# Turning the two-byte halves by transposing transfers, and a table written in six parts

## The chip, the cores and the metric

The kernel runs on one core of one Trainium2 chip. The metric is the device time of one execution in microseconds (us), the median of three runs. One further execution was profiled; all rows below come from it.

## The reference

A layer of cross attention and a routed feed-forward layer, 128 batches of 64 tokens with 128 features, all float32:

```
a  = softmax(log(clip(relu(emb(boxes) @ Wg), 1e-6)) + (LN(x) Wq)(ctx Wk)^T / 8)   # 16 heads of 64
x  = x + (a @ (ctx Wv)) Wo                                                        # plus biases
s  = sigmoid(LN(x) @ gate_w + bias); two best of 8 experts, weights divided by their sum
y  = 0.1 * sum_k w_k * (gelu(LN(x) up_k) down_k)  +  0.1 * (gelu(LN(x) up_s) down_s)  # k: 2 of 8, s: shared
out = x + y / (max|y| + 1e-6)
```

The factor 0.1 cancels nearly in the last line. The products are made with operands split into a high and a low two-byte (bf16) half: three products of halves stand for one of float32.

## The kernel before

Four stages follow each other. The **attention loop** takes 64 tiles of 128 tokens (two batches each). The **middle stage** takes the same tokens as 16 groups of 512: it normalises them, chooses the experts, scatters each token's row (its two halves, and a number) to two places in a DRAM buffer, and computes the shared expert. The **routed stage** computes 72 units of 256 scattered rows; the **last stage** gathers and adds. Each engine has its own instruction stream, written out by hand; they meet in semaphores only. `body(t, u, ...)` of each engine is tile t of the attention loop with u = t % 2.

*Attention loop, per tile t.* TensorE (PE) computes the scores of t (L719), turns the normalised x of tile t+1 (`x_turn`, L667, two turns of 128x128 bf16) and its gate features (`feature_turn`, L673), turns the probabilities of t-1 (`turn_probs`, L746, eight turns in two halves; each half waits for GpSimd's scaling L303 of those probabilities), maps ctx and then x of t+1 to keys and queries (`map_keys`, L689 to L691, 24 products from `ctxT_parts`, then 24 from `xT_parts`), then the gates of t (L730, L736), the output of t-1 (L759) and the values of t (L705). VectorE (DVE) takes row maxima (L509), subtracts them (L515), copies the mapped keys out (L403), multiplies by the gates (L530), sums (L532), inverts (L536). In odd tiles it also makes `fractions` of the box features (L361 to L365) between L403 and L530, in even ones `clip` (L353) at the end. GpSimd (POOL) normalises x of t+2 and splits it (`norm_x`, L275 to L288), scales the probabilities by the inverse sums (L303) and splits ctx. ScalarE (ACT) copies the turned x and features from PSUM (L584, L585), the turned probabilities (L592), the values (L597), and makes the exponentials (L630). SyncE (SP) issues the loads: after the gates of tile t-2 are done it loads the gate sides of t (four transfers, L242), the residual x (L245), and x and ctx of t+2 (L204, L205).

*Before the loop* the key sides of the gates are built in SBUF, SP stores them to DRAM (L233, three transfers of 1600 KB), waits for that, and only then issues the loads of the loop.

*Middle stage.* Groups are routed in chunks that begin at groups 0, 1, 2, 4, 8 and 12. For each group ACT normalises (L1315), makes the high half (L1320), PE turns the float32 rows (L1401), ACT copies the turned rows (L1330), PE computes the logits (L1413). DVE makes the low half of the rows (`rows_low`, L1126). From the turned float32 rows ACT also makes the high half of the turned rows (L1333) and DVE the low half (`turned_low`, L1122). Those two halves are the shared expert's input (`m_xT_parts`). DVE's `choice(k)` (L1143 on) chooses the experts of a chunk. Between groups 4 to 7 DVE also takes the statistics of the later groups (L1093, L1100). GpSimd only issues the 128 scatters (L1069). The shared expert's groups are `shared(c)`: per group four times up product (L1441 to L1443), GELU on ACT (L1352, for even columns also L1356), the split on DVE (`hidden_parts`, L1189, L1193), down product (L1453 to L1455) two columns later, and DVE's `result` (L1200) for the group before. After `shared(7)` DVE computes the whole table of units (`table`, L1213 to L1232, 18 small instructions on one partition, each waiting for the one before).

## Time and profile before

| | |
|---|---|
| median of three runs | 1227.01 us (1226.24 to 1228.99) |
| the profiled execution's own time | 1225.69 us |
| its span, first to last instruction | 1224.0 us |
| busy share of the span | PE 87%, DVE 81%, ACT 68%, POOL 56% |
| attention loop at its pace (200 to 600 us) | PE busy 398 of 400 us, DVE 359, ACT 303, POOL 225; clock 1.00 |
| middle stage, 740 to 900 us | PE busy 95 of 160 us, DVE 114, ACT 113, POOL 109; clock 0.5 to 1.0 |

The clock is the granted TensorE clock as a share of 2.4 GHz; 0.5 is 1.2 GHz. "Busy" of PE counts modelled, overlapping matmuls, so the pace is better read from the starts of neighbouring instructions. A bracket behind a row of the timeline is the idle time just before it and what ended it.

### The profile page before, as it was taken

Reading aid. Unit: us, or ns where it says so; the run is one execution under the profiler, and the core shown is the slowest. Engines: PE = TensorE matmul, PEld = TensorE weight load, DVE = VectorE, ACT = ScalarE, POOL = GpSimd, SP = SyncE. Lnnn points to the kernel's source line nnn. Section 1 sums busy time; section 2 is a strip of 40 time slices with the busy share of each in tenths; the row PEclk is TensorE's granted clock in tenths of the full one; section 3 lists DMA queues with packets and bytes.
Section 4 is the critical chain, followed back from the end, with each engine's and each line's share of the span. In section 5 each row is a group of like instructions: output and inputs, shape, how many; then the busy total and the mean of one; then the engine's idle time right before and its main releaser. Section 6 shows DMA issues by size and latency. Waiting matters only on the chain. (4 is left out here: it accounts for less than half of the span.)

```text
span 1224.0 us, 49828 instructions
## 1 busy us (share of the span) xinstructions
PE 1060.2 (87%) x18020; PEld 856.1 (70%) x18039; DVE 990.8 (81%) x1818; ACT 826.3 (68%) x1514; POOL 686.1 (56%) x964
## 2 busy tenths in 40 slices
PE   2379999999999999999999994566678899999868
PEld 2258788788878787888888773444456788899723
DVE  6668889998888889899888877847677588888737
ACT  5567777777777777777777756777746455555456
POOL 3445555555555555555555532777773477777700
PEclk9689999999999999999999997578889899999979
DMA  3321111111111111111111105211140344444257
GB/s 110 163 47 38 27 35 31 35 31 32 30 32 34 31 35 28 35 31 35 30 32 32 29 13 165 71 51 49 51 85 28 69 93 91 95 89 94 61 178 234
DMA packets 144470, 75.92 MB, mean 62 GB/s; under 512 B 73486, under 2 KB 138001, under 8 KB 144020
## 3 DMA queue, kind: packets, MB, share of 16 engines
q1 hardware_dynamic: 135700, 58.18, 19.3%
q0 software_dynamic: 8704, 16.87, 4.5%
q8 instruction: 40, 0.66, 0.2%
q14 instruction: 26, 0.21, 0.1%
HBM read 38.33 MB, written 28.26 MB: 54 GB/s over the span
## 5 line engine op out<-in xcount | busy, mean ns | idle before, releaser
L303 POOL TENSOR_TENSOR logits<-logits,inverse_sums 128x512 f32<-128x512 f32 x128 | 136.3, 1086 | 183.2 <-DVE inverse_sums L536 183.2
L597 ACT ACTIVATE mapped_values<-ring_psum 128x512 f32<-128x512 f32 x256 | 152.9, 597 | 105.6 <-PE ring_psum L705 96.1
L881 POOL DMA_INDIRECT results_dram<-e_y,e_numbers x144 | 156.9, 1090 | 76.4 <-issue 42.3
L897 ACT ACTIVATE e_hidden<-e_up_psum,up_biases 128x256 f32<-128x256 f32 x288 | 113.1, 475 | 98.8 <-PE e_up_psum L926 92.9
L705 PE MATMUL ring_psum<-value_map_parts,ctxT_parts 128*64 128x512 bf16 x1536 | 178.3, 382 | 0.0
L403 DVE TENSOR_TENSOR keys_and_queries<-ring_psum,bias_cols 128x512 f32<-128x512 f32 x256 | 166.7, 684 | 8.5 <-PE ring_psum L691 8.5
L1069 POOL DMA_INDIRECT slots_dram<-m_rows,rows_to_fill x128 | 133.5, 1043 | 51.9 <-issue 37.5
L705 PEld LDWEIGHTS ring_psum<-value_map_parts,ctxT_parts 128*64 128x64 bf16 x1536 | 89.6, 111 | 65.0 <-issue 2.0
L509 DVE TENSOR_REDUCE row_maximum<-scores_and_gates_psum 128x8 f32<-128x512 f32 x128 | 82.4, 686 | 54.6 <-PE scores_and_gates_psum L719 54.6
L759 PE MATMUL out_psum<-mapped_values,probs_turned_sb 128*64 128x128 f32 x2048 | 125.9, 276 | 0.7 <-ACT probs_turned_sb L592 0.7
L759 PEld LDWEIGHTS out_psum<-mapped_values,probs_turned_sb 128*64 128x64 f32 x2048 | 110.5, 137 | 11.7 <-issue 10.8
L938 PE MATMUL e_down_psum<-expert_parts,e_hidden_parts 128*128 x1728 | 108.2, 219 | 1.6 <-DVE e_y L855 1.6
L938 PEld LDWEIGHTS e_down_psum<-expert_parts,e_hidden_parts 128*128 128x128 bf16 x1728 | 102.4, 98 | 3.6 <-issue 2.0
L689 PE MATMUL ring_psum<-xT_parts,key_query_weight_parts 128*128 128x128 bf16 x512 | 90.7, 221 | 10.2 <-DVE keys_and_queries L403 7.2
L924 PE MATMUL e_up_psum<-e_T,expert_parts 128*128 128x256 bf16 x288 | 79.4, 276 | 16.7 <-DMA e_T<-slots_dram 10.1
L689 PE MATMUL ring_psum<-ctxT_parts,key_query_weight_parts 128*128 128x128 bf16 x512 | 90.3, 221 | 2.7
L690 PE MATMUL ring_psum<-xT_parts,key_query_weight_parts 128*128 128x128 bf16 x512 | 90.8, 221 | 0.0
L691 PE MATMUL ring_psum<-xT_parts,key_query_weight_parts 128*128 128x128 bf16 x512 | 90.7, 221 | 0.0
L868 DVE TENSOR_TENSOR e_hidden_parts<-e_hidden,e_hidden_parts 128x1024 bf16<-128x1024 f32 x72 | 88.2, 1225 | 2.5
L690 PE MATMUL ring_psum<-ctxT_parts,key_query_weight_parts 128*128 128x128 bf16 x512 | 90.0, 220 | 0.0
L691 PE MATMUL ring_psum<-ctxT_parts,key_query_weight_parts 128*128 128x128 bf16 x512 | 89.9, 220 | 0.0
L719 PEld LDWEIGHTS scores_and_gates_psum<-keys_and_queries 64*64 64x64 f32 x4096 | 65.6, 134 | 27.0 <-issue 27.0
(226 smaller groups left out, 2962.2 us busy)
## 6 DMA issues: line engine op xcount, KB each, us to landing
c_results<-results_dram SPq DMA_DIRECT2D x16, 512.0 KB, 4.9
gate_sides_tile<-gate_sides_dram SPq DMA_DIRECT2D x256, 18.8 KB, 1.7
x_tile<-in_x SPq DMA_DIRECT2D x64, 64.0 KB, 1.8
ctxT_tile<-in_ctxT SPq DMA_DIRECT2D x64, 64.0 KB, 2.0
key_centres<-key_table_dram SPq DMA_DIRECT2D x64, 64.0 KB, 4.0
x_again<-in_x SPq DMA_DIRECT2D x64, 64.0 KB, 1.8
out<-c_out SPq DMA_DIRECT2D x16, 256.0 KB, 3.6
gate_sides_dram<-x_sb SPq DMA_DIRECT2D x2, 1600.0 KB, 7.0
```

The lines of the kernel that those rows point to most:

```text
L303: pool.tensor_tensor(z[:, u, heads, :], z[:, u, heads, :], inv[:, u, heads].unsqueeze(2).to_broadcast([P, HP, S]), ALU.mult).then_inc(p_s, 1)
L403: dve.tensor_tensor(kp[:, heads, :], ring[(n + 2) % 3][:, :, :], biases[:, heads].unsqueeze(2).to_broadcast([P, HK, P]), ALU.add).then_inc ...
L597: act.activation(vp[:, n // 2, n % 2 * K4:(n % 2 + 1) * K4, :], ring[n % 3][:, :, :], ACT.Copy).then_inc(ve_s, 1)
L689: pe.matmul(out, amap[:, 0, cols], of[:, u, 0, :], start=True, stop=False)
L690: pe.matmul(out, amap[:, 0, cols], of[:, u, 1, :], start=False, stop=False)
L691: mm = pe.matmul(out, amap[:, 1, cols], of[:, u, 0, :], start=False, stop=True)
L705: mm = pe.matmul(out, cT[:, u, cpart, toks], bmap[:, bpart, e * HP * P + n % 2 * BANK:e * HP * P + (n % 2 + 1) * BANK], start=(k == 0), st ...
L759: mm = pe.matmul(AO[toks, :], pT[:, j, toks], vp[:, b, j, :], start=(j == 0), stop=(j == HP - 1))
L881: pool.indirect_dma_start(results, bass.IndirectOffsetOnAxis(idn[:, q, k:k + 1], 0), y[:, q, k, :], None, bounds_check=2 * T * P - 1, oob_ ...
L897: ins = act.activation(hid[:, u, j, :], ph[:, u, j, :], ACT.Gelu, bias=w["up_bias"][:, bass.ds(e, 1), j:j + 1].rearrange("p e j -> p (e j)"))
L938: mm = pe.matmul(pd[:, k, 0:P], hidp[:, q % 4, n, j, toks], weights, start=(j == 0 and n == 0 and weights is hi), stop=(j == FB - 1 and we ...
L1069: pool.indirect_dma_start(slots, bass.IndirectOffsetOnAxis(dest[:, k, c * Q + q:c * Q + q + 1], 0), row[:, c % R, q, k, :], None).then_inc ...
```

## The change

1. *Attention loop.* The two turns of the split x leave PE (`x_turn`), and the copy of their result leaves ACT. SP issues one transposing transfer per tile instead, from `x_parts` in SBUF to `xT_parts` in SBUF (`turn_x`), after it waited for GpSimd's split of x (`xl_s`) and for the keys of tile t-2 (`kc_s`). For tiles 0 and 1 it stands ahead of the stores of the gate sides, for all others behind the loads of the tile's gate sides. The 24 products from `xT_parts` wait for the transfer's semaphore. GpSimd's copy of the identity to bf16 goes.
2. *Middle stage.* The turned halves are made by 64 transposing transfers of SP, four for each group, from the group's rows, after both halves of the rows are there. ACT's L1333 and DVE's L1122 go. The first up product of a group waits for its four transfers; ACT waits for them too before it writes over the group's rows.
3. *Table of units.* The 18 instructions are divided in six functions of 5, 3, 2, 2, 4 and 2 instructions, which stand behind `shared(8)` to `shared(13)`.

The core of the diff:

```diff
@@ -203,6 +203,14 @@
             def load_inputs(t, u):
                 sp.dma_start(xt[:, u, :], d["x"][at(t, P), :]).then_inc(x_ld[u], 16)
                 sp.dma_start(ct[:, u, :], d["ctxT"][:, at(t, P)]).then_inc(c_ld[u], 16)
+
+            def turn_x(t, u):
+                sp.wait_ge(xl_s, t + 1)
+                hold(sp, w["held_sp"])
+                if not early(t, 2):
+                    sp.wait_ge(kc_s, K4 * (t - 1))
+                    hold(sp, w["held_sp"])
+                sp.dma_start_transpose(xT[:, u, :, :], xs[:, u, :, :].rearrange("p k n -> p (k n)")).then_inc(xt_ld[u], 16)
...
@@ -224,6 +232,8 @@
             sp.dma_start(kron[:, :], d["kron"]).then_inc(cld, 16)
             sp.wait_ge(dif_s, 1)
             load_keys(1)
+            for t in range(2):
+                turn_x(t, t)
             sp.wait_ge(part_s, 5)
             sp.wait_ge(bias_s, 8)
             sp.wait_ge(one_s, 3)
@@ -241,6 +251,7 @@
                 for g in range(NB):
                     sp.dma_start(gs[g * 32:g * 32 + 15, u, :, :], qk[at(t, 2), :, g, :].rearrange("b r n -> r b n")).then_inc(f_ld[u], 16)
                 if not early(t, 2):
+                    turn_x(t, u)
...
@@ -277,7 +288,7 @@
                 pool.tensor_tensor(rs[:, u, :], var[:, u, :], w["minus_half"][:, :], ALU.pow).then_inc(rstd, 1)
                 pool.wait_ge(rstd, 2 * t + 2)
                 if not early(t, 2):
-                    pool.wait_ge(xT_s, t - 1)
+                    pool.wait_ge(xt_ld[u], 16 * i)
                 hold(pool, w["held_pool"])
                 pool.tensor_scalar(xn[:, u, :], xt[:, u, :], mv[:, u, 0:1], rs[:, u, :],
                                    ALU.subtract, ALU.mult).then_inc(xn_s, 1)
...
@@ -325,11 +336,8 @@
                                  bpart[:, k, :].unsqueeze(1).unsqueeze(3).to_broadcast([P, NB, H, 16])).then_inc(bias_s, 1)
             weigh(2)
             weigh(3)
-            pool.wait_ge(ident_ld, 16)
-            pool.tensor_copy(identb[:, :], w["ident"][:, :]).then_inc(cst, 1)
-            pool.wait_ge(cst, 4)
             for t in range(2):
-                norm_x(t, t)
+                norm_x(t, t, 0)
...
@@ -581,7 +589,6 @@
 
             def turned_out(t, u):
                 act.wait_ge(fT_s, t + 1)
-                act.activation(xT[:, u, :, :], XT, ACT.Copy).then_inc(xe_s, 1)
                 act.activation(fts[:, u, :, :], FT, ACT.Copy).then_inc(fe_s, 1)
 
             def probs_out(t):
@@ -657,23 +664,17 @@
                     mm = pe.matmul(maps[:, n * P:(n + 1) * P], wv[rows(r), j, :], wo[rows(r), j, :], start=True, stop=True)
             mm.then_inc(folded, 1)
 
-            def x_turn(t, u):
-                pe.wait_ge(xl_s, t + 1)
+            def feature_turn(t, u, j):
+                pe.wait_ge(cos_s, j + 1)
                 if not early(t, 1):
                     pe.wait_ge(fe_s, t)
                 if not early(t, 3):
                     pe.wait_ge(x2_s, t - 2)
-                for k in range(2):
-                    mm = pe.transpose(XT[:, k, :], xs[:, u, k, :], identb[:, :])
-                mm.then_inc(xT_s, 1)
-
-            def feature_turn(t, u, j):
-                pe.wait_ge(cos_s, j + 1)
                 for b in range(2):
                     mm = pe.transpose(FT[:, b, :], feat[:, u, b].rearrange("p g s c m -> p (g s c m)"), w["ident"][:, :])
                 mm.then_inc(fT_s, 1)
 
-            def map_keys(t, u, first):
+            def map_keys(t, u, i, first):
                 pe.wait_ge(c_s, t + 1)
                 for n in range(K4):
                     if n == 3:
@@ -681,7 +682,7 @@
                     elif n > 0 and not first:
                         pe.wait_ge(pe_s, 2 * (t - 2) + n)
                     if n == 2:
-                        pe.wait_ge(xe_s, t + 1)
+                        pe.wait_ge(xt_ld[u], 16 * (i + 1))
                     of = cT if n < 2 else xT
                     for k in range(HK):
                         out = ring[(n + 2) % 3][:, k, :]
...
@@ -1049,6 +1049,13 @@
                 load_expert(e)
             sp.dma_start(num[:, :], d["unit_numbers"].unsqueeze(0)).then_inc(tab_ld, 16)
             sp.dma_start(bases[:, :], d["bases"].unsqueeze(0)).then_inc(tab_ld, 16)
+            for c in range(C):
+                sp.wait_ge(rh_s, c + 1)
+                sp.wait_ge(rl_s, c + 1)
+                if c >= RX:
+                    sp.wait_ge(up_s, (c - RX + 1) * FB)
+                for q in range(Q):
+                    sp.dma_start_transpose(xnT[:, c % RX, :, q * P:(q + 1) * P], row[:, c % R, q, 0, 0:P].bitcast(BF16)).then_inc(xn_ld[c % RX], 16)
             sp.wait_ge(pad_s, 2)
             sp.wait_ge(tab_s, 1)
             for e in range(E):
...
@@ -1116,10 +1123,6 @@
                 if c >= R:
                     dve.wait_ge(sent[c % R], 16 * 2 * Q * (c // R))
                 dve.tensor_copy(row[:, c % R, :, :, P].bitcast(I32), group(ids, c)).then_inc(id_s, 1)
-
-            def turned_low(c):
-                dve.wait_ge(xh_s, c + 1)
-                dve.tensor_tensor(xnT[:, c % RX, 1, :], ps[:, c % 2, :], xnT[:, c % RX, 0, :], ALU.subtract).then_inc(xl_s, 1)
 
             def rows_low(c):
                 dve.wait_ge(rh_s, c + 1)
...
@@ -1298,8 +1307,18 @@
             expert_low(E)
             for c in range(C):
                 shared(c)
-                if c == 7:
-                    table()
+                if c == 8:
+                    table_uses()
+                elif c == 9:
+                    table_sums()
+                elif c == 10:
+                    table_experts()
+                elif c == 11:
+                    table_ahead()
+                elif c == 12:
+                    table_starts()
+                elif c == 13:
+                    table_numbers()
             result(C - 1)
 
         @block.scalar
...
@@ -1316,6 +1335,7 @@
                 ins.then_inc(rn_s, 1)
                 if c >= R:
                     act.wait_ge(sent[c % R], 16 * 2 * Q * (c // R))
+                    act.wait_ge(xn_ld[(c - R) % RX], 16 * Q * ((c - R) // RX + 1))
                 act.wait_ge(rn_s, c + 1)
                 act.activation(row_part(c, 0), normed[:, c % NR, :, :], ACT.Copy).then_inc(rh_s, 1)
 
@@ -1328,9 +1348,6 @@
                 if c >= 2:
                     act.wait_ge(lg_s, c - 1)
                 act.activation(xT[:, c % 2, :], ps[:, c % 2, :], ACT.Copy).then_inc(xe_s, 1)
-                if c >= RX:
-                    act.wait_ge(up_s, (c - RX + 1) * FB)
-                act.activation(xnT[:, c % RX, 0, :], ps[:, c % 2, :], ACT.Copy).then_inc(xh_s, 1)
                 rows_again(c)
 
             def expert_high(e):
...
@@ -1396,7 +1413,6 @@
                 pe.wait_ge(rn_s, c + 1)
                 if c >= 2:
                     pe.wait_ge(xe_s, c - 1)
-                    pe.wait_ge(xl_s, c - 1)
                 for q in range(Q):
                     mm = pe.transpose(ps[:, c % 2, q * P:(q + 1) * P], normed[:, c % NR, q, :], w["ident"][:, :])
                 mm.then_inc(xT_s, 1)
@@ -1431,7 +1447,7 @@
                 cols = slice(j * P, (j + 1) * P)
                 hi, lo = w["experts"][:, 0, E, cols], w["experts"][:, 1, E, cols]
                 if j == 0:
-                    pe.wait_ge(xl_s, c + 1)
+                    pe.wait_ge(xn_ld[c % RX], 16 * Q * (c // RX + 1))
                 if c == 0 and j == 0:
                     pe.wait_ge(low_s, split_number(E))
                 if i >= 2 and j % 2 == 0:...
```

`table()` becomes `table_uses` (5 instructions), `table_sums` (3), `table_experts` (2), `table_ahead` (2), `table_starts` (4) and `table_numbers` (2), with the same instructions in the same order.

How the instructions stand, at the three places that matter. SyncE ahead of the attention loop, before:

```order
L200 DMA key_centres<-key_table_dram 64x2x128 x2
L233 DMA gate_sides_dram<-x_sb 128x6400 x2
L233 DMA gate_sides_dram<-gate_sides_third 128x6400
L200 DMA key_centres<-key_table_dram 64x2x128 x2
L242 DMA gate_sides_tile<-gate_sides_dram 15x2x320 x4
L245 DMA x_again<-in_x 128x128
L204 DMA x_tile<-in_x 128x128
```

The same place after the change, and the loads of tile 2 behind it:

```order
L200 DMA key_centres<-key_table_dram 64x2x128 x2
L213 DMA_TRANSPOSE xT_parts<-x_parts 128x2x128 x2
L243 DMA gate_sides_dram<-x_sb 128x6400 x2
L243 DMA gate_sides_dram<-gate_sides_third 128x6400
...
L252 DMA gate_sides_tile<-gate_sides_dram 15x2x320 x4
L213 DMA_TRANSPOSE xT_parts<-x_parts 128x2x128
L256 DMA x_again<-in_x 128x128
```

The two transposing transfers of tiles 0 and 1 stand ahead of the stores; in a tile of the loop the transfer stands between the gate sides and the residual.

TensorE at the start of a tile of the attention loop, before (scores, turn of x, turn of the features, turn of the probabilities):

```order
L719 MATMUL scores_and_gates_psum<-keys_and_queries 64x64 x32
L667 MATMUL out_psum<-identity_bf,x_parts 128x128 x2
L673 MATMUL out_psum<-identity_sb,features_sb 128x128 x2
L746 MATMUL ring_psum<-identity_sb,logits 128x128 x8
```

And after:

```order
L720 MATMUL scores_and_gates_psum<-keys_and_queries 64x64 x32
L674 MATMUL out_psum<-identity_sb,features_sb 128x128 x2
L747 MATMUL ring_psum<-identity_sb,logits 128x128 x8
```

The turn of x is gone between the scores and the turn of the probabilities; nothing else moves in the tile.

VectorE around the table, after the change (before, all 18 table rows stood in one piece behind the result of `shared(7)`):

```order
L1203 TENSOR_TENSOR shared_results<-s_down_psum,down_biases 128x512
L1224 CAST table_used<-table_int 1x8
L1225 TENSOR_SCALAR table_row_of<-table_used 1x8
L1226 SCALAR_TENSOR_TENSOR table_units_through<-table_used,table_row_of 1x8
L1196 TENSOR_TENSOR s_hidden_parts<-s_hidden,s_hidden_parts 128x512
L1192 CAST s_hidden_parts<-s_hidden 128x512
L1196 TENSOR_TENSOR s_hidden_parts<-s_hidden,s_hidden_parts 128x512 x2
L1192 CAST s_hidden_parts<-s_hidden 128x512
L1196 TENSOR_TENSOR s_hidden_parts<-s_hidden,s_hidden_parts 128x512
L1203 TENSOR_TENSOR shared_results<-s_down_psum,down_biases 128x512
L1229 TENSOR_TENSOR table_past<-table_tile_numbers,table_units_through 1x576
L1231 TENSOR_REDUCE table_expert<-table_past 1x72
```

Each part now stands between a group's result and the next group's first split.

## Rows read from the trace of the kernel before

**Rows 1.** Timeline of TensorE, an even and an odd tile (start us, us, engine, line)
```profile
402.44 1.16 PE L719 MATMUL scores_and_gates_psum<-keys_and_queries 64*64 64x64 f32 x64
...
413.23 1.16 PE L719 MATMUL scores_and_gates_psum<-keys_and_queries 64*64 64x64 f32 x64
414.33 0.29 PE L667 MATMUL out_psum<-identity_bf,x_parts 128*128 128x128 bf16 x2
414.45 0.39 PE L673 MATMUL out_psum<-identity_sb,features_sb 128*128 128x128 f32 x2
...
416.89 0.22 PE L689 MATMUL ring_psum<-xT_parts,key_query_weight_parts 128*128 128x128 bf16 x1
...
423.54 1.16 PE L719 MATMUL scores_and_gates_psum<-keys_and_queries 64*64 64x64 f32 x64
...
424.98 1.28 PE L746 MATMUL ring_psum<-identity_sb,logits 128*128 128x128 f32 x8
```

**Rows 2.** Timeline of VectorE in the odd tile
```profile
414.00 1.29 DVE L509 TENSOR_REDUCE row_maximum<-scores_and_gates_psum 128x8 f32<-128x512 f32 x2 [0.85 <-PE scores_and_gates_psum L719]
...
423.16 0.25 DVE L536 RECIPROCAL inverse_sums<-exp_sums 128x16 f32<-128x16 f32 x1
```

**Rows 3.** Timeline of GpSimd behind it
```profile
423.50 2.05 POOL L303 TENSOR_TENSOR logits<-logits,inverse_sums 128x512 f32<-128x512 f32 x2 [3.16 <-DVE inverse_sums L536]
```

**Rows 4.** Timeline of SyncE's queue, the gate sides of an even tile
```profile
409.08 2.05 SPq L242 DMA_DIRECT2D gate_sides_tile<-gate_sides_dram  x4
```

**Rows 5.** Timeline, first transposing transfer of the routed stage, SyncE's queue
```profile
949.16 1.32 SPq L835 DMA_TRANSPOSE e_T<-slots_dram  x1
```

**Rows 6.** Timeline of TensorE, who waits for that transfer
```profile
951.96 0.39 PE L924 MATMUL e_up_psum<-e_T,expert_parts 128*128 128x256 bf16 x1 [5.90 <-DMA e_T<-slots_dram]
```

**Rows 7.** Timeline of SyncE's queue ahead of the loop
```profile
47.74 0.83 SPq L233 DMA_DIRECT2D gate_sides_dram<-x_sb  x2
...
61.24 0.81 SPq L242 DMA_DIRECT2D gate_sides_tile<-gate_sides_dram  x2
```

**Rows 8.** Timeline of GpSimd ahead of the loop, x of tile 1
```profile
49.94 0.43 POOL L288 TENSOR_TENSOR x_parts<-x_norm,x_parts 128x128 bf16<-128x128 f32 x1
```

**Rows 9.** Timeline of VectorE, first statistics inside the loop
```profile
66.48 0.29 DVE L392 BATCH_NORM_STATS2 bn<-x_tile 128x6 f32<-128x128 f32 x1 [6.51 <-DMA x_tile<-in_x]
```

**Rows 10.** Timeline of VectorE, groups 4 to 7 of the middle stage
```profile
779.83 0.69 DVE L1122 TENSOR_TENSOR m_xT_parts<-m_turn_psum,m_xT_parts 128x512 bf16<-128x512 f32 x1 [0.79 <-ACT m_xT_parts L1333]
...
790.42 0.23 DVE L1143 TENSOR_TENSOR d_z<-m_logits_psum,gate_bias 128x128 f32<-128x128 f32 x1
```

**Rows 11.** Timeline of TensorE, the logits of groups 6 and 7
```profile
783.05 3.58 PE L1413 MATMUL m_logits_psum<-gate_weights,m_xT 128*128 128x8 f32 x16
```

**Rows 12.** Timeline of VectorE, the table of units
```profile
895.44 0.15 DVE L1213 CAST table_first_free<-d_base 1x8 int32<-1x8 f32 x1
...
896.98 0.74 DVE L1222 TENSOR_TENSOR table_past<-table_tile_numbers,table_units_through 1x576 f32<-1x576 f32 x1
```

**Rows 13.** Timeline of TensorE behind the table
```profile
902.38 0.29 PE L1453 MATMUL s_down_psum<-expert_parts,s_hidden_parts 128*128 128x128 bf16 x1 [5.46 <-DVE s_hidden_parts L1193]
```

**Rows 14.** Timeline of ScalarE, first GELU of groups 8 and 9
```profile
894.32 0.69 ACT L1352 ACTIVATE s_hidden<-s_up_psum,up_biases 128x512 f32<-128x512 f32 x1 [0.63 <-PE s_up_psum L1443]
...
907.71 0.69 ACT L1352 ACTIVATE s_hidden<-s_up_psum,up_biases 128x512 f32<-128x512 f32 x1 [1.87 <-PE s_up_psum L1443]
```

**Rows 15.** Windows (us, busy of PE, PEld, DVE, ACT, POOL; PEclk, DMA, GB/s)
```profile
902.00:907.00 5.00, 4.40 (x28) 3.27 (x30) 3.13 (x7) 1.95 (x3) 4.09 (x4) 0.50 0.69 137
```

**Rows 16.** Timeline of VectorE, first split of groups 14 and 15
```profile
935.43 0.69 DVE L1193 TENSOR_TENSOR s_hidden_parts<-s_hidden,s_hidden_parts 128x512 bf16<-128x512 f32 x1 [0.21 <-ACT s_hidden_parts L1356]
...
940.70 0.69 DVE L1193 TENSOR_TENSOR s_hidden_parts<-s_hidden,s_hidden_parts 128x512 bf16<-128x512 f32 x1 [0.21 <-ACT s_hidden_parts L1356]
```

**Rows 17.** Timeline of TensorE, first down products of group 15
```profile
941.76 0.22 PE L1453 MATMUL s_down_psum<-expert_parts,s_hidden_parts 128*128 128x128 bf16 x1
```

**Rows 18.** Timeline of GpSimd, the last scatter
```profile
931.02 1.06 POOL L1069 DMA_INDIRECT slots_dram<-m_rows,rows_to_fill  x1 [0.30 <-issue]
```

53 lines of the change are left out of this document (27 added, 26 removed).

## The prediction

> **What bounds the kernel now.** I read the windows first: in the attention loop TensorE is busy nearly all the time, which invites the thought that every product taken away shortens it. So I went to the timeline. An even tile starts its scores at 402.44 us, the odd one at 413.23, the next even one at 423.54 [rows 1]: 10.79 us for the even tile and 10.31 for the odd one, though TensorE has the same products in both. The half microsecond more is a wait inside the turn of the probabilities of the even tile, 1.28 us from 424.98 on [rows 1]. It waits for GpSimd's scaling, which runs from 423.50 to 425.55 [rows 3], and that waits for VectorE's inverse sums at 423.16 + 0.25 = 423.41. VectorE starts the odd tile at 414.00, after the scores, and its timeline shows no idle time from there to 423.41 [rows 2]. So in each pair one chain sets the pace: scores of the odd tile, 9.4 us of VectorE without a break, 2.05 us of GpSimd, second half of the turned probabilities in the even tile. TensorE's other work lies beside this chain as long as it is done before 425.55.
>
> Ahead of the loop the bound is a transfer: SyncE issues the stores of the gate sides at 47.74, they have landed at 61.24, and only then come the loads of the loop [rows 7]; VectorE's first statistics in the loop wait for one of them until 66.48, with 6.51 us idle [rows 9], and its copies of the mapped keys, which TensorE needs, stand behind that. In the middle stage the bound changes: VectorE in groups 4 to 7 up to the choice at 790.42 [rows 10], and after group 8 TensorE, whose products follow each other without a gap at 5.27 us per group (the first splits of two groups stand at 935.43 and 940.70 [rows 16]). GpSimd's last scatter starts at 931.02 and takes 1.06 [rows 18]; the routed stage issues its first transposing transfer at 949.16 [rows 5]. The scatters are not the bound, but not far from it.
>
> **The change part by part.** *Turns of x in the loop.* Removed from TensorE: from the turn of x to the next instruction 414.45 - 414.33 = 0.12 us per tile [rows 1]. Both turns of a pair lie inside the chain above: one follows the odd tile's scores, the other stands in the even tile ahead of the turned probabilities. TensorE will reach them 0.24 us earlier and find GpSimd's second half at the same time, since neither VectorE's nor GpSimd's part of the chain gets shorter. What is late next is the same wait, 0.24 us longer. From there to the next odd scores no turn of x is left to save. ACT's copy of the turned x goes as well, but VectorE's 9.4 us have no gap that an earlier ACT could close. I cost the loop at 0, with ends -8 (all 64 turns count in full, 64 x 0.12 = 7.7) and 0.
>
> Added to the loop: one transposing transfer per tile on SyncE. It stands behind the gate sides, whose four issues run from 409.08 to 411.13 [rows 4]. The split x it waits for is there by then (GpSimd normalises two tiles ahead). No row shows a transposing transfer out of SBUF. The nearest is the one of the routed stage, 256 rows out of DRAM: 1.32 us of issue, and the product that waits for it starts 951.96 - 949.16 = 2.80 us after the issue began [rows 5, 6]. Issued by 411.6 (0.5 for its two waits, my estimate), it would have landed at 414.4; the first product from the turned x starts at 416.89 [rows 1]. So 2.5 us are to spare, and the residual and the x loads behind it on SyncE are not waited for until a tile later. Between half and one and a half times 2.80 it costs nothing; above 5.3 us from issue to use it costs what is over, in 32 pairs. I take 0.
>
> On these turns the page "VectorE: DVE Perf Modes" of the Trainium skill, section "The three transpose paths", speaks against the change: it gives 390 ns for a 128x128 bf16 turn on TensorE and 1309 ns by the DMA crossbar, and its rules say to use TensorE where PSUM will do as destination. By its figures the loop would lose 64 x 2 x 0.39 = 50 us of TensorE work, an estimate which the trace refutes, since two turns hold the next instruction back by 0.12 us; two crossbar turns of 1.3 us would still be hidden.
>
> *Ahead of the loop.* The transfers of tiles 0 and 1 are put before the stores of the gate sides, and SyncE waits in order. The split x of tile 1 is ready at 49.94 + 0.43 = 50.37 [rows 8]. Then the transfer's issue (0.6 to 1.3, for half the rows of the known one [rows 5]) and the stores, at 51.3 instead of 47.74 [rows 7]: 3.6 us. GpSimd drops a copy of the identity ahead of x, worth 0.3 to 0.5, so I take +3.3, with ends +1.2 (the issue alone, if GpSimd gets x through while VectorE is idle) and +4.5. All of it reaches the loop, because everything behind the stores waits for them.
>
> *Turned halves in the middle stage.* VectorE drops 0.69 us per group, ACT about as much. Where does it count? In groups 4 to 7 VectorE works without a break but for waits on just this ACT copy: 4 x 0.69 + 0.79 [rows 10] = 3.5, less a little overlap: -3.4. The logits of the last two groups, 3.58 us of TensorE from 783.05 on [rows 11], end at 786.6 and would be the next bound, just ahead of the new choice at 787.0; ends -2.4 and -3.5. In groups 0 to 3 the choice waits for the logits and in groups 8 to 15 the halves stand in front of a wait for GELU: 0. The 64 new transfers queue on SyncE, 1.3 us each at worst [rows 5], 5.2 us per group. Those of group 0 can go when its rows are there, and TensorE reads them only after the choice of groups 4 to 7 at 790.42 [rows 10]; from then on a group of the shared expert takes 5.27 us or more. I cost them at nothing.
>
> *The table.* It stands on VectorE from 895.44; TensorE goes on at 902.38 after 5.46 us idle, one split (0.69) behind it [rows 12, 13], so the table takes 6.2 us. The clock then is 0.50, 1.2 GHz, from 902 to 907 [rows 15]. First GELU of group 8 at 894.32, of group 9 at 907.71 [rows 14]: 13.39 instead of 5.27, so the table costs 8.1 us. Spread, its parts take (eight short steps in 896.98 - 895.44 = 1.54, so 0.19 each, the four long ones 0.74 and a little more [rows 12]) 0.96, 0.58, 1.55, 1.55, 1.0 and 0.55. Each stands before a group's first split, where VectorE has 0.21 us idle, and that split ends at 940.70 + 0.69 = 941.39, 0.37 before TensorE uses it at 941.76 [rows 16, 17]. So 0.58 of each part is free, the rest is a gap of TensorE: 0.4 + 0 + 1.0 + 1.0 + 0.4 + 0 = 2.8. The part is worth -8.1 + 2.8 = -5.3; ends -8.1 (all hidden) and -2.
>
> Sum: 0 + 3.3 - 3.4 - 5.3 = -5.4 us on the profiled execution's 1225.69 us, 1220.3. The runs' median is 1.3 us higher; on it I forecast 1221.6, with 1217.5 to 1225.5 as this case's own range.
>
> **The rivals.** *TensorE's time counts in full.* If TensorE and not the chain through VectorE and GpSimd set the pace, the loop would give 7.7 us more: 1213.9. For it: TensorE is busy 99% of the loop. Against it: the half microsecond of wait in each even tile.
>
> *The transposing transfers land late.* Place: the even tile's x is wanted 5.3 us after its transfer can be issued. If an SBUF to SBUF turn takes longer from issue to landing, TensorE waits in the middle of the key products, and the chain with it, 32 times the excess; 1 us over makes 1221.6 + 32 = 1254, and the kernel is slower than before from an excess of 0.25 us on. For it: no row shows this kind of transfer, and the four loads of the gate sides stand ahead of it. Against it: 2.80 us in the routed stage, where the DMA engines have more to do.
>
> *The table's parts cost as much as the table.* The gaps of about 1 us in four groups running could take the clock to 1.2 GHz, as the gap of 5.46 us did; then this part gives nothing and the time is 1226.9. Against it: those gaps would be a fifth of 5.46 us, with full columns of products between them.
>
> *The scatters become the bound.* After the gains the shared expert ends 8.7 us sooner, 940.5 on the old scale; the last scatter is out at 932.1, with some 5 us for landing and the stage's end (my estimate) 937. If the new transfers slow the scatters by over 0.03 us each, GpSimd ends the stage and takes back up to 3 us: 1224.5.
>
> **How the numbers follow.** The forecast 0.52, TensorE in full 0.12, late transfers 0.11, costly parts 0.13, scatters 0.12. This kernel's measurement tells about 0.2%, 2.5 us, from no change: faster means below 1224.6, slower above 1229.5. Faster: 0.45 of the forecast, 0.12, 0.06 of the scatters and 0.02 of the costly parts: 0.65. Slower: all late transfers and 0.07 of the others at the ends of their terms (the stores +4.5, little from the table): 0.18. Within: 0.17. The range from 1213 to 1230 leaves out most of the late transfers and some of the fast end.
>
> **What would show it.** Right: pairs of tiles still take 21.1 us, with the even tile's turned probabilities 0.24 us longer; the stores of the gate sides issued at 50 to 52 us; the choice of groups 4 to 7 3.4 us nearer to the end of group 3; groups 8 to 13 of the shared expert at 5.3 to 6.3 us each, none at 13. Wrong: pairs of 20.9 us or less, a wait of TensorE's products from the turned x for a transfer, or a clock of 0.5 between groups 8 and 14.

## The result, and the profile after

The changed kernel takes 1215.64 us (median of 4 runs, 1215.32 to 1218.23) where the kernel before takes 1226.62 (4 runs beside them, 1225.43 to 1228.99): 11.0 us less, a ratio of 0.9903 with a 95% interval of 0.9886 to 0.992. The forecast was 1221.6. The time lies below this case's own range, 1217.5 to 1225.5, and inside the wider one, 1213 to 1230. The gain is twice the one forecast, and the profile shows that one term of the sum carries the difference.

The starts of TensorE's scores give the pace of the attention loop. First two of the kernel before, that of tile 1, with which the steady part of the loop begins, and that of the last tile:

```profile
75.62 1.16 PE L719 MATMUL scores_and_gates_psum<-keys_and_queries 64*64 64x64 f32 x64
...
729.24 1.16 PE L719 MATMUL scores_and_gates_psum<-keys_and_queries 64*64 64x64 f32 x64
```

Then the timeline of the changed kernel: SyncE, VectorE and TensorE ahead of the loop, and TensorE in an even, an odd and an even tile (the scores are L720, the turned probabilities L747) and at the end of the loop:

```profile
44.84 6.14 SPq L213 DMA_TRANSPOSE xT_parts<-x_parts  x2
51.18 0.90 SPq L243 DMA_DIRECT2D gate_sides_dram<-x_sb  x2
...
66.18 1.71 SPq L252 DMA_DIRECT2D gate_sides_tile<-gate_sides_dram  x4
...
70.28 0.29 DVE L400 BATCH_NORM_STATS2 bn<-x_tile 128x6 f32<-128x128 f32 x1 [12.98 <-DMA x_tile<-in_x]
...
79.09 1.16 PE L720 MATMUL scores_and_gates_psum<-keys_and_queries 64*64 64x64 f32 x64
...
402.82 1.16 PE L720 MATMUL scores_and_gates_psum<-keys_and_queries 64*64 64x64 f32 x64
...
413.50 1.16 PE L720 MATMUL scores_and_gates_psum<-keys_and_queries 64*64 64x64 f32 x64
...
423.72 1.16 PE L720 MATMUL scores_and_gates_psum<-keys_and_queries 64*64 64x64 f32 x64
...
425.08 1.23 PE L747 MATMUL ring_psum<-identity_sb,logits 128*128 128x128 f32 x8
...
726.55 1.16 PE L720 MATMUL scores_and_gates_psum<-keys_and_queries 64*64 64x64 f32 x64
```

Tile 1 starts 3.5 us later (79.09 against 75.62): the stores of the gate sides are issued at 51.18 instead of 47.74 [rows 7], the first loads of the loop at 66.18 instead of 61.24. From there to the last tile it is 647.5 us instead of 653.6: 6.2 us less over 31 pairs, 0.20 us per pair (20.90 instead of 21.10 [rows 1]). The even tile takes 10.68 instead of 10.79 us, the odd one 10.22 instead of 10.31.

In the middle stage the choice of groups 4 to 7 is read off VectorE's `d_z`, and the table off the results of groups 7 to 13 (L1203); behind each of those of groups 7 to 12 one part of the table stands. Then come the last result, GpSimd's last scatter and the first transfer of the routed stage:

```profile
784.17 0.23 DVE L1146 TENSOR_TENSOR d_z<-m_logits_psum,gate_bias 128x128 f32<-128x128 f32 x1
...
896.48 0.68 DVE L1203 TENSOR_TENSOR shared_results<-s_down_psum,down_biases 128x512 f32<-128x512 f32 x1
...
902.13 0.68 DVE L1203 TENSOR_TENSOR shared_results<-s_down_psum,down_biases 128x512 f32<-128x512 f32 x1
...
907.78 0.68 DVE L1203 TENSOR_TENSOR shared_results<-s_down_psum,down_biases 128x512 f32<-128x512 f32 x1
908.38 0.80 DVE L1229 TENSOR_TENSOR table_past<-table_tile_numbers,table_units_through 1x576 f32<-1x576 f32 x1
909.22 0.74 DVE L1231 TENSOR_REDUCE table_expert<-table_past 1x72 f32<-1x576 f32 x1
...
914.06 0.68 DVE L1203 TENSOR_TENSOR shared_results<-s_down_psum,down_biases 128x512 f32<-128x512 f32 x1
...
931.19 0.68 DVE L1203 TENSOR_TENSOR shared_results<-s_down_psum,down_biases 128x512 f32<-128x512 f32 x1
...
937.48 0.69 DVE L1203 TENSOR_TENSOR shared_results<-s_down_psum,down_biases 128x512 f32<-128x512 f32 x1 [0.34 <-PE s_down_psum L1471]
...
927.66 1.14 POOL L1076 DMA_INDIRECT slots_dram<-m_rows,rows_to_fill  x1 [0.30 <-issue]
...
940.64 1.29 SPq L834 DMA_TRANSPOSE e_T<-slots_dram  x1
```

From the last scores to the choice it is 784.17 - 726.55 = 57.6 us instead of 790.42 - 729.24 = 61.2 [rows 10]: 3.6 less. The results of groups 7 to 13 follow each other in 5.65, 5.65, 6.28, 6.21, 5.65 and 5.27 us; the sum is 3.1 us over six times the 5.27 of a group without a part. The routed stage begins at 940.64 instead of 949.16 [rows 5], 8.5 us sooner; from its first to its last transfer it takes the same 200 us, and the stages at the end give back 1.0.

Of the profiled executions, that of before is 0.9 us under its median and that of after (1218.23) 2.6 us over its own, so the traces show 7.5 us and the medians 11.0. The windows (us, busy time of PE, PEld, DVE, ACT, POOL, then the granted clock, DMA share, GB/s) show one place where this execution of the changed kernel was unlucky. First the changed kernel, then the one before, in the same microseconds. They lie around the shared expert's groups 3 and 4; the changed kernel is about 6 us further there (result of group 3 at 859.4 against 865.4):

```profile
852.60:862.90 10.30, 8.87 (x46) 6.55 (x48) 4.92 (x8) 8.04 (x17) 8.17 (x8) 0.50 0.40 96
...
883.40:941.30 57.90, 49.46 (x554) 35.15 (x560) 46.91 (x90) 35.13 (x54) 35.02 (x33) 1.00 0.24 61
```

```profile
852.60:862.90 10.30, 6.39 (x54) 5.09 (x53) 5.66 (x11) 8.95 (x19) 8.03 (x8) 0.85 0.16 51
```

The clock was 0.50, 1.2 GHz, for all of these 10.3 us instead of a part of them, and from the result of group 3 to that of group 5 it took 2.4 us more than before. The second row of the changed kernel says what matters for the change: from 883.4 to 941.3, where the table was, the clock is 1.00 throughout.

### The profile page after: what moved, and what is told of

Same layout as the page of the kernel before. It is cut to its first block and busy times, and to the rows that moved or that the text cites. A ratio compares the mean times of both kernels' runs of the same rounds, so it can differ in the third digit from the quotient of the medians.

```text
span 1216.5 us, 49800 instructions
## 1 busy us (share of the span) xinstructions
PE 1058.7 (87%) x17892; PEld 854.0 (70%) x17911; DVE 972.3 (80%) x1802; ACT 808.3 (66%) x1434; POOL 695.3 (57%) x963
## 5 line engine op out<-in xcount | busy, mean ns | idle before, releaser
L538 DVE SCALAR_TENSOR_TENSOR logits<-scores_and_gates_psum,logits 128x1024 f32<-128x1024 f32 x64 | 78.3, 1224 | 9.0 <-PE scores_and_gates_psum L737 5.5
```

## Experiments

All times are medians beside runs of the kernel before on the same chip, whose medians were 1227.32 (e1 to e4), 1227.81 (e5 to e8), 1227.44 (e9 to e11) and 1227.43 (e12, f1, f2); the changed kernel's 1215.64 stood beside 1226.62. A run is therefore compared with the changed kernel by what each is under the kernel before beside it; the changed one is 11.0 under. "The pair" is the median distance of the scores of two odd tiles, between 240 and 660 us of the trace.

**The three parts alone.** The kernel before with one part of the change each.

```diff
 e1:  table() behind group 7  ->  its six parts behind groups 8 to 13
 e2:  x_turn and ACT's copy   ->  turn_x, ahead of the loop and in it
 e3:  L1122, L1333            ->  64 transposing transfers
```

> Only the table of units is spread over groups 8 to 13; the turns in the attention loop and in the middle stage are those of the kernel before. Theory (each part is worth what its own stretch shows, and the parts add): 8.1 us go with the table's gap and low clock, 2.8 to 3.1 come back in the parts, so -5 us; no clock of 0.5 between the results of groups 6 and 14. Rival (the scatters end the stage as soon as it is shorter): GpSimd's last scatter here is where it was in the kernel before, 931.0, and with some 5 us for landing the stage can't end before 937; it would end at 942, so that no part is lost: also -5, but a wait for the scatters would show after the last result. Rival (the parts cost as much as the table): 0.

> Only the turns of x in the attention loop go by transposing transfer (with the two transfers ahead of the loop); the middle stage and the table are those of the kernel before. Theory (the loop's own pace changed, and ahead of it the stores wait): scores of tile 1 at 79.1 instead of 75.6, +3.5; a pair of tiles 20.9 instead of 21.1, 31 times, -6.2; together -2.7 us. Rival (the loop gains nothing by itself, the 0.2 us per pair came from somewhere else in the changed kernel): +3.5 us. Rival (TensorE's time counts in full): pairs of 20.86 at once with the turned probabilities' wait unchanged.

> Only the middle stage's halves are turned by transfers; loop and table are those of the kernel before. Theory: the choice of groups 4 to 7 comes 57.6 us after the last scores instead of 61.2, and nothing after it changes: -3.5 us, with the table's gap of 5.5 us still there. Rival: the 64 transfers slow the scatters or bring TensorE's clock down for longer in groups 3 to 5 of the shared expert, as the profile of the changed kernel shows (results of groups 3 to 5 take 2.4 us more there, with a clock of 0.5 for 10.3 and 6.8 us instead of 3.5 and 3.4): then -1 us.

Table alone 1222.40 us against 1227.32 (ratio 0.9956, 0.9939 to 0.9973): -4.9. The parts' gaps sum to 2.8 us, and the clock is 1.00 from 898.6 to 942.0; the last scatter is not waited for. Loop alone 1225.13 (0.9984, 0.9973 to 0.9995): -2.2; the pair is 20.90 us, tile 1 starts at 77.6 and not at 79.1, since the start of the kernel varies by about a microsecond between executions. Middle stage alone 1223.11 (0.9966, 0.9953 to 0.9978): -4.2; the choice comes 57.6 us after the last scores. The rival with the clock describes its profiled execution (a clock of 0.5 for longer in groups 3 to 5) but not the median. The parts add: -4.9 - 2.2 - 4.2 = -11.3, against -11.0 measured together. By the traces 6 us of gain are in the loop, where the forecast had none, and they don't need the rest of the change: from tile 1 to the last tile it is 647.5 us in e2 as in the changed kernel.

**The stores first.**

```diff
-            for t in range(2):
-                turn_x(t, t)
             sp.wait_ge(part_s, 5)
...
             for k in range(3):
                 sp.dma_start(qk[:, 5 * k:5 * (k + 1)]...
+            for t in range(2):
+                turn_x(t, t)
```

> The changed kernel with the transfers of tiles 0 and 1 moved behind the stores of the gate sides. Theory (the stores' wait is what the 3.5 us ahead of the loop are): the stores are issued at 47.7 again, the first loads of the gate sides at 61 to 62, the scores of tile 1 at 75.6 to 76 instead of 79.1, while TensorE's first products from the turned x wait until about 53; -3.3 to -3.5 us against the changed kernel, about 1212.2 on the median. Rival (the 4.9 us later gate sides are not what the loop waits for, x itself is): no change against the changed kernel. Rival (transfers behind three long stores land late, since the stores fill the queues): the first scores move to 65 or later, and nothing or little is gained.

1211.70 us (4 runs; 0.9867, 0.9851 to 0.9883): 15.6 under the kernel before, 4.6 more than the changed kernel gave. The timeline of TensorE:

```profile
61.31 0.29 PE L690 MATMUL ring_psum<-xT_parts,key_query_weight_parts 128*128 128x128 bf16 x1 [10.35 <-DMA xT_parts<-x_parts]
...
64.89 1.99 PE L720 MATMUL scores_and_gates_psum<-keys_and_queries 64*64 64x64 f32 x64 [0.83 <-issue]
...
74.32 1.16 PE L720 MATMUL scores_and_gates_psum<-keys_and_queries 64*64 64x64 f32 x64
```

The theory's size was about right and its picture wrong: behind the stores the transfer of tile 0, issued at 49.2, is used only at 61.3, some 12 us later, where a transfer in the loop lands 2.3 us after its issue. The first scores come ten microseconds late, as the last rival said, and still tile 1 starts 4.8 us sooner than in the changed kernel. There VectorE's statistics wait for the load of x until 70.28; here the loads are issued at 60.7, and VectorE takes the same statistics at 67.54, behind the late first scores and without a wait.

**Which chain sets the pace of the loop?** The next look was at what meets at the gating of the odd tile. Timeline of the kernel before: VectorE's three steps of the fractions and its gating (L530), ACT's first copy of the tile, last table load and exp, GpSimd's split of x:

```profile
419.04 0.53 DVE L361 SCALAR_TENSOR_TENSOR turns<-distances,turn_offsets 128x256 f32<-128x256 f32 x1
419.61 0.41 DVE L363 TENSOR_SCALAR whole_turns<-turns 128x256 f32<-128x256 f32 x1
420.05 0.57 DVE L365 SCALAR_TENSOR_TENSOR turns<-whole_turns,turns 128x256 f32<-128x256 f32 x1
420.65 1.23 DVE L530 SCALAR_TENSOR_TENSOR logits<-scores_and_gates_psum,logits 128x1024 f32<-128x1024 f32 x1
...
414.88 0.38 ACT L584 ACTIVATE xT_parts<-out_psum 128x256 bf16<-128x256 bf16 x1 [0.94 <-PE out_psum L673]
...
418.26 1.28 ACT L630 ACT_TABLE_LOAD   x1
419.56 1.06 ACT L630 ACTIVATE logits<-logits 128x1024 f32<-128x1024 f32 x1
...
419.00 0.29 POOL L286 CAST x_parts<-x_norm 128x128 bf16<-128x128 f32 x1 [0.17 <-POOL x_norm L282]
```

And of the changed kernel, whose odd tile starts at 413.50 (that of before at 413.23 [rows 1]):

```profile
419.24 0.41 DVE L369 SCALAR_TENSOR_TENSOR turns<-distances,turn_offsets 128x256 f32<-128x256 f32 x1
419.69 0.29 DVE L371 TENSOR_SCALAR whole_turns<-turns 128x256 f32<-128x256 f32 x1
420.02 0.58 DVE L373 SCALAR_TENSOR_TENSOR turns<-whole_turns,turns 128x256 f32<-128x256 f32 x1
420.71 1.23 DVE L538 SCALAR_TENSOR_TENSOR logits<-scores_and_gates_psum,logits 128x1024 f32<-128x1024 f32 x1
...
415.06 0.38 ACT L592 ACTIVATE features_turned_sb<-out_psum 128x256 f32<-128x256 f32 x1 [0.86 <-PE out_psum L674]
...
419.62 1.06 ACT L637 ACTIVATE logits<-logits 128x1024 f32<-128x1024 f32 x1
...
419.25 0.55 POOL L297 CAST x_parts<-x_norm 128x128 bf16<-128x128 f32 x1 [0.17 <-POOL x_norm L293]
```

In the kernel before both chains end at the same moment: exp at 419.56 + 1.06 = 420.62, the fractions at 420.05 + 0.57 = 420.62, in the median 7.38 us after the scores (all medians below are counted so). In the changed one exp ends at 7.19 and the fractions at 7.11. ACT is sooner for two reasons: it has one copy less ahead of the turned probabilities, and its first copy starts 415.06 - 413.50 = 1.56 us after the scores instead of 414.88 - 413.23 = 1.65, since TensorE no longer turns x ahead of the features. VectorE is sooner because it gets to its fractions 0.06 us earlier, one hundredth ahead of GpSimd's cast instead of four hundredths behind it, and then it is the cast that takes 0.55 instead of 0.29 us. What each chain was worth was tested from both sides, first by putting work back or taking it away in the changed kernel:

```diff
 e5:  turned_out():  + act.activation(spare[:, u, :, :], FT, ACT.Copy)
 e6:  norm_x(), ahead of the cast, odd tiles:  + pool.wait_ge(frc_s, i + 2)
 e7:  odd tile:   - logs(i + 2)
      even tile:  squares(i + 2), waves(i + 1), + logs(i + 2) on ACT;
                  clip(i + 2) from the end to behind keys_out on VectorE
 e8:  e6 and e7
```

> The changed kernel with one more copy on ACT per tile (the turned features once more, 256 values a lane in two bytes, into a tile that nothing reads): ACT is as loaded as in the kernel before, TensorE and GpSimd are as in the changed one. Theory (in the odd tile two chains meet at VectorE's gating, its own keys and fractions, ready at 7.11 us after the scores, and ACT's copies, two table loads and exp, ready at 7.19, and the later sets the pace): exp ends 0.2 later, at 7.4, the pair of tiles goes back to 21.1 us, 6 us slower than the changed kernel. Rival (only VectorE's own chain counts; it got shorter because GpSimd no longer comes first): pair 20.9, no change.

> The changed kernel, but in odd tiles GpSimd splits x only when VectorE's fractions are done, so that the two never run side by side. Theory of two chains: the three fractions take 0.3 us each instead of 0.41, 0.29 and 0.59, and end at 6.75 instead of 7.11 after the scores, but exp still ends at 7.19, so the pair stays 20.9 us (20.87 at best). Rival (VectorE's chain alone): pair 20.55, 11 us faster than the changed kernel. Rival (no slowing of one by the other): fractions as before, all unchanged.

> The changed kernel with squares, clip and logs in the even tile only: ACT takes the squares ahead of the waves and the logs behind them, VectorE clips ahead of the gating; the odd tile has one ACT table load instead of two ahead of exp. Theory of two chains: exp of the odd tile ends near 5.5 instead of 7.19, then VectorE's fractions at 7.11 are the later: the pair gets 0.08 shorter, 20.82 us, -2.5 us in all. Rival (ACT alone sets the pace): the pair is shorter by all of TensorE's wait, 20.46. Rival (the even tile becomes the chain, since clip costs VectorE 0.3 us there and the values' copies on ACT start 0.3 us later): pair 21.1 or more.

> Both edits together: GpSimd's late split and squares, clip and logs in the even tile. Theory of two chains: neither alone gave more than 0.1 us per pair, together the gating of the odd tile starts at 6.8 instead of 7.22 us, the pair takes 20.46 to 20.5 us, and TensorE's wait for the turned probabilities of the even tile (0.44 us) is all but gone: -12 to -14 us against the changed kernel, 1202 to 1204. Rival (TensorE or the even tile sets the pace from 20.8 on): 20.8, -3 us.

| | fractions end | exp ends | gating starts | pair | median us | against before, beside it |
|---|---|---|---|---|---|---|
| before | 7.38 | 7.38 | 7.41 | 21.10 | 1226.6 | |
| changed | 7.11 | 7.19 | 7.22 | 20.90 | 1215.6 | -11.0 |
| e5, ACT's copy back | 7.11 | 7.30 | 7.34 | 21.02 | 1220.3 | -7.5 |
| e6, late split | 6.95 | 7.19 | 7.22 | 20.91 | 1216.4 | -11.5 |
| e7, logs in the even tile | 7.11 | 5.46 | 7.03 | 20.70 | 1210.3 | -17.5 |
| e8, both | 6.95 | 5.46 | 6.87 | 20.55 | 1204.7 | -23.1 |

The pair follows the start of the gating, to a few hundredths, in all of them. Against the changed kernel the medians say +3.5, -0.5, -6.5 and -12.1, each to about 3 us, and 31 pairs say +3.6, +0.2, -6.2 and -10.9. e5 has VectorE and GpSimd as in the changed kernel and loses 0.12 us per pair by ACT alone. The copy delays exp by 0.12 and not by the 0.2 I expected, so it is not all that the change took from ACT's chain: ACT is as loaded as in the kernel before, and exp still ends 0.08 sooner than there (7.30 against 7.38). That is what ACT's first copy starts sooner, 1.57 against 1.64 in the median, behind TensorE's shorter turns. Timeline of ACT and VectorE in an odd tile with scores at 393.23, the gating behind exp:

```profile
394.80 0.38 ACT L593 ACTIVATE spare_copy<-out_psum 128x256 bf16<-128x256 f32 x1 [0.86 <-PE out_psum L676]
...
399.48 1.06 ACT L639 ACTIVATE logits<-logits 128x1024 f32<-128x1024 f32 x1
...
400.57 1.22 DVE L539 SCALAR_TENSOR_TENSOR logits<-scores_and_gates_psum,logits 128x1024 f32<-128x1024 f32 x1 [0.23 <-ACT logits L639]
```

e6 frees VectorE alone: the third fraction takes 0.43 instead of 0.58 us and nothing is gained, as the theory said. e7 frees ACT alone. It gave 0.2 us per pair and not 0.08: the gating now starts at 7.03, before the fractions have ended in the record, while behind exp it starts 0.03 after it. Waiting for one's own engine is cheaper than waiting for another by about 0.1 us here. e8 gave 0.35 per pair; I had expected 0.40 to 0.44.

**Both chains in the kernel before.**

```diff
 f1:  the edit of e6, in the kernel before
 f2:  the edit of e7, in the kernel before
```

> The kernel before, with GpSimd's split of x in odd tiles only behind VectorE's fractions. Theory of two chains (in the kernel before both were ready at 7.38 us after the odd scores, and VectorE's three fractions took 0.53, 0.41 and 0.57 us because GpSimd was at work beside them): the fractions take 0.41, 0.29 and 0.43 and end near 7.05, exp still ends at 7.38, and the pair stays 21.1. Rival (VectorE's chain alone set the pace of the kernel before): 20.8 to 20.9. Rival (GpSimd beside it is not why the fractions took longer): fractions as before.

> The kernel before, with squares, clip and logs in the even tile only. Theory of two chains: exp of the odd tile ends near 5.7 instead of 7.38, VectorE's fractions still end at 7.38, and since VectorE goes on at once from its own last fraction the gating starts at 7.3 instead of 7.41: pair 21.0. Rival (ACT alone set the pace): 20.6 or less.

f1: 1228.29 us against 1227.43 (1.0006, 0.9996 to 1.0015), pair 21.09. Timeline of VectorE in an odd tile:

```profile
397.37 0.41 DVE L364 SCALAR_TENSOR_TENSOR turns<-distances,turn_offsets 128x256 f32<-128x256 f32 x1
397.82 0.29 DVE L366 TENSOR_SCALAR whole_turns<-turns 128x256 f32<-128x256 f32 x1
398.14 0.42 DVE L368 SCALAR_TENSOR_TENSOR turns<-whole_turns,turns 128x256 f32<-128x256 f32 x1
398.98 1.22 DVE L533 SCALAR_TENSOR_TENSOR logits<-scores_and_gates_psum,logits 128x1024 f32<-128x1024 f32 x1 [0.41 <-ACT logits L633]
```

With GpSimd out of the way the fractions take 0.41, 0.29 and 0.42 us and end 0.37 sooner, and VectorE then waits 0.41 for exp. f2: 1222.76 (0.9956, 0.9947 to 0.9966), pair 20.96: exp ends at 5.65, the fractions, beside GpSimd, still at 7.37, and the gating starts at 7.29 instead of 7.41. Timeline of VectorE, scores at 389.57:

```profile
396.38 0.56 DVE L365 SCALAR_TENSOR_TENSOR turns<-whole_turns,turns 128x256 f32<-128x256 f32 x1
396.86 1.21 DVE L532 SCALAR_TENSOR_TENSOR logits<-scores_and_gates_psum,logits 128x1024 f32<-128x1024 f32 x1
```

So the two chains were not worth the same. An earlier VectorE alone gave nothing in either kernel (f1, e6). An earlier ACT alone gave 0.14 us per pair in the kernel before, 4.7 us in the median, and 0.20 in the changed one (f2, e7), until VectorE's own fractions were the bound, in the kernel before at 7.29. The changed kernel's gating at 7.22 needs both: ACT 0.19 sooner, and VectorE's fractions sooner for the last 0.07. Of ACT's 0.19 the copy is 0.12 (e5); the 0.08 that e5 leaves I put down to TensorE's turn of x, by the traces; leaving out that turn alone was not tried. Nor were the 0.06 us tried by which VectorE reaches its fractions earlier: in the trace its last key copy waits a little for TensorE in the kernel before, and not in the changed one, and TensorE gets there 0.08 earlier for the turns it no longer makes.

**More of the same, and the combination.**

```diff
 e9:   e7, and the third fraction ahead of the even tile's key copies
 e10:  the table in nine parts, behind groups 7 to 15
 e11:  turn_x(0, 0), load_inputs(2, 0) ahead of the stores, turn_x(1, 1) behind
 e12:  e7, e10, e11, and the third fraction behind the first key copy
```

> The changed kernel with squares, clip and logs in the even tile, and with the last of the three fractions taken out of the odd tile: VectorE does it in the next even tile, ahead of the copies of the keys. Theory of two chains: the odd tile's gating starts 0.3 us earlier than with the logs moved alone (7.03), near 6.65, and TensorE's own products then set the pace: the pair takes 20.45 us (20.9 less the 0.44 that TensorE still waits), -13 us against the changed kernel, about 1202. Rival (the fraction delays the even tile's key copies by 0.3 to 0.5 us, and these, which the products wait for through the ring of three banks, become the bound): 20.7 to 20.9.

> The changed kernel with the table in nine parts, one in each of groups 7 to 15, none of them longer than one long step or three short ones. Theory (each part has 0.58 us free, the rest is a gap): the four long steps of 0.74 cost 0.2 to 0.3 each, the others nothing; 1 us instead of the 3.1 us of the six parts, so groups 7 to 14 of the shared expert at 5.27 to 5.6 us each, -2.1 us against the changed kernel. Rival (a part costs a fixed amount, whatever its length): nine parts cost more than six, +1.5 us. Rival (GpSimd's scatters now end the stage): no gain.

> The changed kernel with only tile 0's transfer and the x and context loads of tile 2 ahead of the stores of the gate sides, and tile 1's transfer behind them. Theory: SyncE has time for tile 0's transfer (44.8 to 46.1) and the two loads before the stores are ready at 47.7, so the stores go out at 47.7 to 48; VectorE's statistics of tile 2, which waited for a load until 70.3, start at once after the first scores, and the loop waits for the gate sides alone, which land near 64: the scores of tile 1 at 70 to 72 instead of 79.1, -7 to -8 us against the changed kernel and 2.5 to 4 less than with both transfers behind the stores. Rival (tile 1's transfer lands late behind the stores, as it did with both of them there, near 62, and the key copies wait for it): 72 to 73.5.

> The changed kernel with what the runs so far point to: squares, clip and logs in the even tile; the last fraction in the even tile too, but behind the first copy of the keys and not ahead of it; tile 0's transfer and tile 2's loads ahead of the stores, tile 1's transfer behind them; the table in nine parts. Theory (TensorE's products wait in the ring only for the first copy of the keys, which is no longer delayed, so the pair takes TensorE's own 20.45 to 20.5 us): 31 pairs at 0.42 us less, -13; the start -4.8 to -6; the table -1.6; 1195 to 1197 us. Rival (the even tile's chain is still too long by the fraction): pair 20.65, 1201.

e9: 1211.07, 16.4 under the kernel before where e7 was 17.5 under, pair 20.68. The odd tile's gating starts at 6.41, but the even tile's first key copy starts 0.3 us later than in e7 and TensorE's products behind it wait 0.23 us for it: the rival was right. e10: 1214.01 (0.9886, 0.9867 to 0.9904), 13.4 under the kernel before and so 2.4 better than the changed one, within the noise of both; the parts cost 1.4 us in their groups instead of 3.1, the long ones 0.17 each, as 0.74 less the free 0.58 says, but the parts of three short steps 0.03 to 0.24 where nothing was expected, and the last group 0.26. e11: 1210.87, 16.6 under the kernel before and 5.6 better than the changed one; tile 1 starts at 72.96. The transfer behind the stores is late again, issued at 49.78 and used at 63.26, and the time is the one that the rival gave. But it is not what ends last: the key products that waited for it are through by 66, and TensorE then waits 1.07 us more, until 67.07, for the gate sides, whose loads are issued at 62.97. e12: 1198.98 us (5 runs, 1197.56 to 1199.49; 0.9768, 0.9754 to 0.9781), 28.4 us under the kernel before, where the changed one is 11.0 under; I had expected 1195 to 1197. Its pair is 20.51 us. Timeline of TensorE, the scores of two tiles:

```profile
381.06 1.16 PE L728 MATMUL scores_and_gates_psum<-keys_and_queries 64*64 64x64 f32 x64
...
391.29 1.16 PE L728 MATMUL scores_and_gates_psum<-keys_and_queries 64*64 64x64 f32 x64
```

They are 10.23 us apart, and 10.28 behind the other kind of tile: the half microsecond of wait in the even tile, from which the prediction set out, is gone, and TensorE's own products are the bound.

## Why the prediction was right or wrong

*The loop, costed at 0: this step failed.* It measured -6.2 us (31 pairs at 0.20). The failing sentence is that ACT's copy goes as well "but VectorE's 9.4 us have no gap that an earlier ACT could close". I read from VectorE's row without idle time [rows 2] that nothing but VectorE's own length counts. It had no gap because ACT's exp ended in the very hundredth in which its fractions did, and behind its fractions alone VectorE would have begun the gating 0.12 us sooner (7.29 in f2 against 7.41). So ACT was in the chain that set the pace: scores, TensorE's turns, ACT's copies, two table loads, exp, gating. The change shortened it twice, by the copy, 0.12, and by the turn of x, 0.08. With this the argument on TensorE fails by half as well: the 0.12 us of its turn are hidden by the wait for GpSimd in the even tile, but in the odd tile the turn stood ahead of ACT's copies, and 0.08 of it reached the gating. Nor was VectorE's length a constant: three of its instructions were 0.12 to 0.15 us longer than without GpSimd beside them (f1), and a shift of 0.06 us decided which of the two engines lost. The page "SBUF — State Buffer" of the Trainium skill, section "SBUF: two separate sides", says that VectorE, in an instruction with two inputs in SBUF beside a GpSimd instruction that reads SBUF, and GpSimd share a pair of ports, which the one that starts first keeps for the whole instruction. The traces agree in who loses: started 0.04 us behind GpSimd's cast, VectorE's fraction took 0.53 instead of 0.41; started 0.01 ahead of it, the cast took 0.55 instead of 0.29. They do not show a wait for the whole of the other's record, which would have been 0.25 and 0.40 us; it was 0.12 and 0.26. I named a shorter pair as the sign of a wrong forecast, and gave "TensorE in full" 1213.9 for it; that rival came close in the total by luck, for another reason than its own: e8 and e12 take the pair to 20.55 and 20.51 with TensorE's products unchanged, so TensorE was not the bound at 20.90.

*Transfers in the loop, at nothing: right.* The issues' view lists, for the changed kernel, issue to landing:

```profile
xT_parts<-x_parts SPq DMA_TRANSPOSE x64, 2.3
m_xT_parts<-m_rows SPq DMA_TRANSPOSE x64, 2.4
```

2.3 us in the median against the 2.80 taken from the routed stage. No product in the steady loop waits for one. The page "VectorE: DVE Perf Modes" of the Trainium skill, section "The three transpose paths", gives 1309 ns for one 128x128 turn; a transfer here turns two, and takes 1.2 us of SyncE's queue and 2.3 to landing. The page's rule, on which the prediction drew, speaks for TensorE only where PSUM will do as destination. Here the turned x had to be copied out of PSUM, and that copy, 0.12 us per pair in e5, is the larger half of the gain. The rival of late transfers did come true where I had not looked for it, behind the 4.8 MB of stores (e4, e11).

*Ahead of the loop +3.3: right.* +3.5 in the profile, stores at 51.18 where 51.3 was said. Single profiles differ here: the eight with both transfers ahead of the stores start tile 1 at 77.44 to 79.09 us, the five with none at 74.61 to 75.72, and the middles of both, 77.9 and 75.1, are 2.7 apart. e4 confirms the cause by undoing it.

*Halves in the middle stage -3.4: right*, -3.6 in the profile and in e3's, with GpSimd's scatters and the later groups unmoved.

*The table -8.1 + 2.8: right.* The parts' gaps are 3.1 us here and 2.8 in e1, in the order forecast (0.38, 0.38, 1.0, 0.94, 0.38, 0 against 0.4, 0, 1.0, 1.0, 0.4, 0), the clock stays at 1.00, and alone the part is worth -4.9 where -5.3 was said. So the rival of the costly parts falls. That of the scatters falls too, but its margin shrank: the last scatter stays where it was after the last scores (201.1 us, 201.8 before [rows 18]), while the last result comes 210.9 us after them instead of 216.9. Between the end of the one and the start of the other 8.7 us are left of 14.0, and 6.5 in e12; nothing waits for the scatters yet, and the new transfers did not slow them.

Put together, the terms as they were measured give 3.5 - 6.2 - 3.6 - 5.0 = -11.3 us (5.0 is 8.1 less the parts' 3.1), or -12.1 with 2.7 ahead of the loop; the medians say -11.0.

## What to carry to other kernels

An engine without idle time proves that nothing it waits for is late, not that it alone is the chain: at each instruction of it that has another engine's result as an operand, look up when that result was ready, and call a producer that ends within 0.1 us of the consumer's start a second critical chain, and follow it back to what releases it. Two chains that end together need not be worth the same: here shortening VectorE's alone counted nothing (f1, e6), shortening ACT's alone 0.14 and 0.20 us per pair (f2, e7), and both together 0.35 (e8). When an instruction's duration differs between the same place of two traces, look at what VectorE and GpSimd were doing side by side before calling it noise.

## What the hardware showed that was not expected

- A transposing transfer from SBUF to SBUF takes 1.2 us of SyncE's queue and 2.3 us to landing, but about 12 us to its first use when it is issued behind three stores of 1.6 MB each (issued at 49.2, used at 61.3 in e4; 49.78 and 63.26 in e11).
- Waiting for its own previous result cost VectorE 0.1 us less than waiting for ACT's: the gating starts 0.08 us before the recorded end of the fractions (e7, e8), and 0.03 behind the recorded end of exp. Over 31 pairs that would be 0.11 x 31 = 3.4 us, an estimate.
- A load of ACT's table took 1.28 us in every case, and the function started 0.01 us behind it where it waited for nothing else (417.82 and 417.83 in the kernel before). The page "ScalarE: Activation LUTs" of the Trainium skill, section "What ACT_TABLE_LOAD costs", has 1283 ns and a drain of 1380 ns beside it; the trace shows the first and not the second.
- The granted clock in groups 1 to 5 of the shared expert differs between executions of one kernel: in the profiled executions of the eight kernels from before to e6, the stretch from 740 to 960 us spent 92 to 106 us at 0.50, and the runs of one kernel spread by up to 7 us. The results of these groups then follow each other with about 1 us more or less (9.21 or 10.5, 14.43 or 15.49 us). Differences of 2 us between two single profiles in this stage say nothing.
